# Two sums in a metaformer layer: from accumulating transfers to arithmetic on POOL

## The chip, the cores and the metric

The kernel runs on one core of a Trainium2 chip. The time is device microseconds of one launch; three runs of the kernel before gave 2046.73, 2048.55 and 2054.33 us, a median of 2048.55 us. Engines are named as in the profile: PE multiplies matrices, DVE and ACT do arithmetic on rows of 128 partitions, POOL too, and POOL also issues the transfers whose descriptors software writes; SP issues the loads and stores of main memory.

## The reference, cut to what matters

The input is x of shape (4, 128, 128, 128): four images, 128 channels, 128 x 128 places. Each place is one token of 128 channels.

```python
x = x + _block(_ln_c(x)) + _block(_ln_c(x).transpose(0,1,3,2)).transpose(0,1,3,2)

def _block(...):                      # token by token, so both calls give the same
    t = _ln(t, ln0_g, ln0_b)
    t = t + silu(_ln(t, ln1_g, ln1_b)) @ W_out.T          # attention-like sum
    y2 = _ln(t, ln2_g, ln2_b) @ W_whiten.T
    k  = square(relu(y2 @ W_key.T)) @ W_value.T
    return t + sigmoid(y2 @ W_recep.T) * k

# then, over the tokens t of the new x:
p, i = top_k(softmax(_ln_t(t) @ router_w + router_b), 2)   # of 8 experts
t = t + sum_k p_k * (_ln_t(t) @ expert_w[i_k] + expert_b[i_k])
```

Because the block works on each token alone, the kernel computes it once and doubles it. It computes all eight experts for each token and weighs them with gates of which six are zero.

## The kernel before, in words

The tokens are cut into 128 groups of 512 (four tiles of 128 tokens). The work of a group is spread over a pipeline of eight steps, and in step s the engines work on groups s+2 down to s-7. The order of the instructions in a step is written out by hand, one list per engine, with semaphores between them; there is no planner. `x_in`, `t0` and `y_out` have two buffers; `x_tok`, `t1`, `x1` and `weighted` have four (`UNROLL`), picked by the group's number modulo 4.

What one step does, in the engine lists that matter here:

- **DVE**, in this order: `make_t0` (L775), the low parts of `z3` and `z2` (L785, L800), `gated_kv` (L812), the turn of the logits (L817), the sum `x1` = `gated_kv` + `t1` of group s-3 (L823), statistics and the top two of the router, the mean and variance of the row X1 (L738 and L739 in the form 128x4), the sum `t1` = `att` + `t0` of group s-1 (L860, waits for PE), the statistics of `t1`, then mean and variance of the rows X, T0, T1 together (L738 and L739 in the form 128x12). Then the turn of the finished y of group s-7 into `y_out` (L895), `weigh(0)` (L885), `turn_x` of group s+2 (L745) which writes `x_tok`, its statistics (L729), `weigh(2)`, `weigh(3)` (L885), and `make_centred` of group s+1 (L750).
- **POOL**, in this order: the issue of the first halving of the experts' sum of group s-5 (8 to 4 terms, L936), then the issue of x_tok into t1 of group s-2 (L940), the issue of the last halving of group s-6 (2 to 1), the power and shift of row X1 (L972, L974), the power and shift of the rows X, T0, T1 (L982, L985) that wait for the 128x12 form of L739, the issue of x1 into `weighted` of group s-6 (L940), and the second halving of group s-5 (4 to 2). Small one-element sums (`paced`, L950, L962, L992) stand ahead of the issues and carry the waits.
- **ACT** normalises, makes the silu, the relu and its square, the gate, and weighs expert tile 1.
- **PE** does all products, the turns of tokens to channels, and for the last two groups the sum of the experts as well.

The buffer rule around the change: `turn_x` of group g overwrites the `x_tok` buffer of group g-4, which the sum of x_tok into t1 reads. In step s the DVE turns group s+2, so it waits for the sum of group s-2, which POOL issues in the same step s. These are the two ends of it:

```python
def turn_x(g, q, k):                                   # DVE, L742
    dve.wait_ge(x_loaded[k], load_count(g, k))
    wait_for(dve, carried_ready, g - UNROLL, 16)
```

`t1` with x in it is read by the sum `x1` (L823) of step s+1. The y sum of group s-6 is read by L895 of the next step, and its buffer x1 is written again by L823, which waits for it too.

Of the kernel before, what the change touches and what calls it, by code (L numbers as in the profile page):

```python
# [35 lines left out]
UNROLL = 4  # L36
ACT = mybir.ActivationFunctionType
ALU = mybir.AluOpType
# [27 lines left out]
def metaformer_layer(  # L66
# [38 lines left out]
    with ExitStack() as ctx:  # L105
# [16 lines left out]
        def tiled(t):  # L122
            return t[:].rearrange("p (t c) -> p t c", t=TILES)
# [5 lines left out]
        minus_half = sb("minus_half", [P, 3, TILES])  # L129
# [27 lines left out]
        x_tok = sb("x_tok", [P, UNROLL, TILES, C])  # L157
# [9 lines left out]
        t1 = sb("t1", [P, UNROLL, TILES, C])  # L167
# [8 lines left out]
        x1 = sb("x1", [P, UNROLL, TILES, C])  # L176
# [12 lines left out]
        weighted = sb("weighted", [P, UNROLL, E, TOKENS])  # L189
        paced = sb("paced", [P, 3, UNROLL])  # L190
# [25 lines left out]
        x_tok_ready, z1_ready, silu_ready, z2_ready, z2_hi_ready = (  # L216
            sem(n) for n in ("x_tok_ready", "z1_ready", "silu_ready", "z2_ready", "z2_hi_ready"))
# [25 lines left out]
        def halved(g):  # L243

            return isinstance(g, int) and g == GROUPS - 3
# [5 lines left out]
        def direct(g):  # L251

            return isinstance(g, int) and g >= GROUPS - 2
# [5 lines left out]
        def live(g):  # L259

            return 0 <= g < GROUPS if isinstance(g, int) else True

        def wait_for(eng, semaphore, g, per=1, extra=0):

            if live(g):
                eng.wait_ge(semaphore, count(g, per, extra))
# [412 lines left out]
        def _(dve):  # L679
# [61 lines left out]

            def turn_x(g, q, k):  # L742
                dve.wait_ge(x_loaded[k], load_count(g, k))
                wait_for(dve, carried_ready, g - UNROLL, 16)
                dve.transpose(x_tok[:, q].rearrange("p t (j r) -> p t j r", r=BLOCK), block_order(x_in[:, k, :])).then_inc(x_tok_ready, 1)  # L745

            def make_centred(g, q):
# [20 lines left out]
            def step(s, q):  # L768
# [49 lines left out]

                if live(s - 3):
                    dve.wait_ge(gated_kv_ready, count(s - 3))  # L820
                    wait_for(dve, carried_ready, s - 3, 16)
                    wait_for(dve, y_sum_ready, s - 7, 16)
                    dve.tensor_tensor(x1[:, (q - 3) % UNROLL], tiled(gated_kv), t1[:, (q - 3) % UNROLL], ALU.add).then_inc(x1_ready, 1)  # L823

                wait_for(dve, logits_ready, s - 4)
# [63 lines left out]
                if live(place) and not direct(place):  # L889
                    g = place  # L890
                    slot = g % UNROLL if isinstance(g, int) else (q - 7) % UNROLL
                    wait_for(dve, y_sum_ready, g, 16)
                    if live(place - 2):
                        dve.wait_ge(y_stored[1 - k], load_count(place - 2, 1 - k))
                    dve.transpose(block_order(y_out[:, 1 - k, :]), weighted[:, slot, 0].rearrange("p (t j r) -> p t j r", t=TILES, r=BLOCK)  # L895
                                  ).then_inc(y_ready, 1)
# [21 lines left out]
        @block.gpsimd  # L918
        def _(pool):
            pool.memset(over_c[:], 1.0 / C)  # L920
            pool.memset(less_over_c[:], -1.0 / C).then_inc(fills_ready, 1)
            for e in range(E):
                pool.memset(expert_ids[:, :, e:e + 1], float(e))


            for row, eps in ((X, EPS * EPS_CHANNEL / (1.0 + EPS)), (T1, 4 * EPS), (T0, 4 * EPS), (X1, EPS)):
                pool.memset(eps_rows[:, row, :], eps)
            pool.memset(full_rout[:], 0.0)
            pool.memset(minus_half[:], -0.5).then_inc(constants_ready, 1)
            pool.wait_ge(constants_ready, 1)  # L930

            def step(s, q):
                k = q % SLOTS

                def add_halves(slot, n, done):
                    pool.dma_start(weighted[:, slot, 0:n].rearrange("p e t -> p (e t)"),  # L936
                                   weighted[:, slot, n:2 * n].rearrange("p e t -> p (e t)"), accum_op=ALU.add).then_inc(done, 16)

                def add_tokens(dst, src, done):
                    pool.dma_start(dst, src, accum_op=ALU.add).then_inc(done, 16)  # L940

                if halved(s - 5):
                    pool.wait_ge(paired_ready, TILES)
                    wait_for(pool, quarters_added, s - 6, 16)
                    pool.tensor_tensor(paced[:, 0, q:q + 1], minus_half[:, 0, 0:1], minus_half[:, 0, 0:1], ALU.add)
                    add_halves((q - 5) % UNROLL, 2, quarters_added)
                elif live(s - 5) and not direct(s - 5):
                    wait_weighted(pool, s - 5, SCALAR_TILE)
                    wait_weighted(pool, s - 5, TILES - 1)
                    pool.tensor_tensor(paced[:, 0, q:q + 1], minus_half[:, 0, 0:1], minus_half[:, 0, 0:1], ALU.add)  # L950
                    add_halves((q - 5) % UNROLL, 4, halves_added)

                if live(s - 2):
                    wait_for(pool, z2_ready, s - 2)
                    if live(s + 1):
                        wait_for(pool, x_tok_ready, s + 1)
                    else:
                        wait_for(pool, carried_ready, s - 3, 16)
                if not direct(s - 6):
                    wait_for(pool, quarters_added, s - 6, 16)  # L960
                if live(s - 2) or live(s - 6):
                    pool.tensor_tensor(paced[:, 1, q:q + 1], minus_half[:, 0, 0:1], minus_half[:, 0, 0:1], ALU.add)  # L962
                if live(s - 2):
                    slot = (q - 2) % UNROLL
                    add_tokens(t1[:, slot].rearrange("p t c -> p (t c)"), x_tok[:, slot].rearrange("p t c -> p (t c)"), carried_ready)
                if live(s - 6) and not direct(s - 6):
                    add_halves((q - 6) % UNROLL, 1, experts_added)

                if live(s - 3):
                    wait_for(pool, var_x1_ready, s - 3)  # L970
                    wait_for(pool, z3_ready, s - 4)
                    pool.tensor_tensor(rstd[:, X1], var_eps[:, X1], minus_half[:, 0], ALU.pow).then_inc(rstd_x1_ready, 1)  # L972
                    wait_for(pool, rstd_x1_ready, s - 3)
                    pool.tensor_tensor(shift[:, X1], neg_mean[:, X1], rstd[:, X1], ALU.mult).then_inc(shift_x1_ready, 1)  # L974
                if statistics_rows(s):
                    pool.wait_ge(var_eps_ready, count(s + 1))
                if live(s) or live(s - 1):
                    lo, hi = (X if live(s + 1) else T0 if live(s) else T1), (T1 if live(s - 1) else T0) + 1
                    wait_for(pool, z1_ready, s - 1)
                    wait_for(pool, z2_ready, s - 2)  # L980
                    wait_for(pool, t0_ready, s)
                    pool.tensor_tensor(rstd[:, lo:hi], var_eps[:, lo:hi], minus_half[:, 0:hi - lo], ALU.pow).then_inc(rstd_t_ready, 1)  # L982
                    rows = slice(max(lo, T0), hi)
                    pool.wait_ge(rstd_t_ready, count(s + 1))
                    pool.tensor_tensor(shift[:, rows], neg_mean[:, rows], rstd[:, rows], ALU.mult).then_inc(shift_t_ready, 1)  # L985
                if live(s - 6) and not direct(s - 6):
                    wait_for(pool, experts_added, s - 6, 16)
                    wait_for(pool, y_sum_ready, s - 7, 16)
                if not direct(s - 5) and not halved(s - 5):
                    wait_for(pool, halves_added, s - 5, 16)  # L990
                if live(s - 5) or live(s - 6):
                    pool.tensor_tensor(paced[:, 2, q:q + 1], minus_half[:, 0, 0:1], minus_half[:, 0, 0:1], ALU.add)  # L992
                if live(s - 6) and not direct(s - 6):
                    slot = (q - 6) % UNROLL
                    add_tokens(weighted[:, slot, 0], x1[:, slot].rearrange("p t c -> p (t c)"), y_sum_ready)
                if live(s - 5) and not direct(s - 5) and not halved(s - 5):
                    add_halves((q - 5) % UNROLL, 2, quarters_added)

            pool.wait_ge(var_eps_ready, 1)
            pool.tensor_tensor(rstd[:, X], var_eps[:, X], minus_half[:, 0], ALU.pow).then_inc(rstd_t_ready, 1)  # L1000
            run_steps(pool, step)


# [36 lines left out]
```

## Time and profile before

| what | value |
|---|---|
| runs | 2046.73, 2048.55, 2054.33 us |
| the profiled execution | 2043.71 us, its span 2041.9 us |
| PE busy | 2020.1 us (99%) |
| DVE busy | 1907.4 us (93%) |
| ACT busy | 1833.7 us (90%) |
| POOL busy | 1115.7 us (55%) |
| transfers | 368.24 MB, mean 180 GB/s |

The span is the time between the first and last instruction in the trace; the profiled execution's own time is 1.8 us above it. A busy share is an average over all steps. Issues of transfers by POOL (DMA_DIRECT2D) take time on POOL's own list.

### The profile page before, as it was taken

Reading aid. Unit: us, or ns where it says so; the run is one execution under the profiler, and the core shown is the slowest. Engines: PE = TensorE matmul, PEld = TensorE weight load, DVE = VectorE, ACT = ScalarE, POOL = GpSimd, SP = SyncE. Lnnn points to the kernel's source line nnn. Section 1 sums busy time; section 2 is a strip of 40 time slices with the busy share of each in tenths; the row PEclk is TensorE's granted clock in tenths of the full one; section 3 lists DMA queues with packets and bytes.
Section 4 is the critical chain, followed back from the end, with each engine's and each line's share of the span. In section 5 each row is a group of like instructions: output and inputs, shape, how many; then the busy total and the mean of one; then the engine's idle time right before and its main releaser. Section 6 shows DMA issues by size and latency. Waiting matters only on the chain.

```text
span 2041.9 us, 44399 instructions
## 1 busy us (share of the span) xinstructions
PE 2020.1 (99%) x13464; PEld 1761.1 (86%) x13464; DVE 1907.4 (93%) x6170; ACT 1833.7 (90%) x4484; POOL 1115.7 (55%) x1553
## 2 busy tenths in 40 slices
PE   7999999999999999999999999999999999999999
PEld 6888888888888888888888888888888888888887
DVE  6899999999999999999999999999999999999987
ACT  4999998999999999999999999999999999999995
POOL 2455555565555555555555555555555555555553
PEclk9999999999999999999999999999999999999999
DMA  3499999999999999999999999999999999999997
GB/s 76 94 188 189 184 187 187 189 182 190 184 190 184 190 184 187 189 189 184 185 186 192 183 188 188 189 181 192 184 189 184 193 183 186 185 191 185 181 177 146
DMA packets 240992, 368.24 MB, mean 180 GB/s; under 512 B 27251, under 2 KB 159603, under 8 KB 224756
## 3 DMA queue, kind: packets, MB, share of 16 engines
q0 software_dynamic: 90864, 296.79, 77.5%
q1 hardware_dynamic: 146448, 66.72, 13.8%
q10 hardware_dynamic: 3444, 1.91, 0.4%
q8 instruction: 109, 1.79, 0.3%
q14 instruction: 127, 1.04, 0.1%
HBM read 35.01 MB, written 33.55 MB: 34 GB/s over the span
## 4 chain that ended last, share of the span: by engine, by line
PE 90%; DMA 7%; POOL 1%; ACT 1%; DVE 1%; issue 1%; SPq 0%; POOLq 0%; DVEq 0%; ACTq 0%
PE psum L423 20%; PE psum L352 16%; PE psum L354 16%; PE psum L353 16%; PE psum L388 8%; DMA weighted<-weighted 6%; PE psum L490 5%; PE psum L505 5%; PE psum L445 2%; PE psum L360 1%; DMA t<-x_tok 0%; PE psum L401 0%; POOL weighted L940 0%; ACT z L548 0%; POOL rstd L982 0%
## 5 line engine op out<-in xcount | busy, mean ns | idle before, releaser
L423 PE MATMUL psum<-wvalue,squared 128*128 128x128 f32 x4096 | 499.1, 275 | 1.4 <-ACT squared L614 1.4
L885 DVE TENSOR_TENSOR weighted<-psum,gates 128x1024 f32<-128x1024 f32 x384 | 466.4, 1221 | 28.0 <-PE psum L354 22.9
L423 PEld LDWEIGHTS psum<-wvalue,squared 128*128 128x128 f32 x4096 | 477.4, 192 | 1.6 <-ACT squared L614 1.6
L548 ACT ACTIVATE z<-t,shift,rstd 128x128 f32<-128x128 f32 x1024 | 430.4, 534 | 12.9 <-POOL shift L985 12.9
L936 POOL DMA_DIRECT2D weighted<-weighted x377 | 406.9, 1080 | 35.1 <-issue 35.1
L352 PE MATMUL psum<-exp_hi,z_hi 128*128 128x512 f32 x1024 | 414.8, 405 | 1.0 <-DVE weighted L885 1.0
L354 PE MATMUL psum<-exp_hi,z_lo 128*128 128x512 f32 x1024 | 404.8, 395 | 0.0
L353 PE MATMUL psum<-exp_lo,z_hi 128*128 128x512 f32 x1024 | 403.7, 394 | 0.0
L982 POOL TENSOR_TENSOR rstd<-var_eps,minus_half 128x12 f32<-128x12 f32 (+1 forms) x129 | 290.0, 2248 | 144.7 <-DVE var_eps L739 144.7
L609 ACT ACTIVATE relu<-psum 128x512 f32<-128x512 f32 x512 | 304.1, 594 | 19.3 <-PE psum L354 7.3
L649 ACT ACTIVATE weighted<-psum,gates 128x128 f32<-128x128 f32 x1024 | 278.1, 382 | 38.3 <-PE psum L354 36.9
L614 ACT ACTIVATE squared<-relu 128x512 f32<-128x512 f32 x512 | 307.9, 631 | 0.0
L388 PE MATMUL psum<-ident,z 128*128 128x128 f32 x1536 | 238.1, 278 | 5.8 <-ACT z L548 5.7
L962 POOL TENSOR_TENSOR paced<-minus_half 128x1 f32<-128x1 f32 x132 | 34.4, 262 | 376.9 <-DMA weighted<-weighted 367.6
L354 PEld LDWEIGHTS psum<-exp_hi,z_lo 128*128 128x128 f32 x1024 | 192.9, 188 | 44.9
L352 PEld LDWEIGHTS psum<-exp_hi,z_hi 128*128 128x128 f32 x1024 | 193.4, 189 | 41.4 <-DVE weighted L885 1.6
L353 PEld LDWEIGHTS psum<-exp_lo,z_hi 128*128 128x128 f32 x1024 | 193.4, 189 | 39.3
L388 PEld LDWEIGHTS psum<-ident,z 128*128 128x128 f32 x1536 | 177.3, 141 | 49.2 <-issue 25.6
L548 ACT ACTIVATE z<-x,shift,rstd 128x128 f32<-128x128 f32 x512 | 211.2, 497 | 2.2 <-POOL shift L974 2.2
L352 PE MATMUL psum<-z_hi,mix_hi 128*128 128x512 f32 x512 | 213.1, 416 | 0.0
L353 PE MATMUL psum<-z_lo,mix_hi 128*128 128x512 f32 x512 | 202.4, 395 | 0.0
L354 PE MATMUL psum<-z_hi,mix_lo 128*128 128x512 f32 x512 | 202.4, 395 | 0.0
(99 smaller groups left out, 3655.7 us busy)
## 6 DMA issues: line engine op xcount, KB each, us to landing
weighted<-weighted POOLq DMA_DIRECT2D x125, 1024.0 KB, 9.0
weighted<-weighted POOLq DMA_DIRECT2D x126, 512.0 KB, 5.9
x_in<-in_x SPq DMA_DIRECT2D x512, 64.0 KB, 2.1
t<-x_tok POOLq DMA_DIRECT2D x128, 256.0 KB, 6.2
weighted<-weighted POOLq DMA_DIRECT2D x126, 256.0 KB, 7.2
weighted<-x POOLq DMA_DIRECT2D x126, 256.0 KB, 3.8
out<-y_out SPq DMA_DIRECT2D x504, 64.0 KB, 2.0
raw_exp<-in_expert_w ACTq DMA_DIRECT2D x1, 512.0 KB
```

The costliest lines, as they stand in the source:

```text
L352: pe.matmul(dst, lhs_hi, rhs_hi, start=True, stop=False)
L353: pe.matmul(dst, lhs_hi, rhs_lo, start=False, stop=False)
L354: return pe.matmul(dst, lhs_lo, rhs_hi, start=False, stop=True)
L388: last = pe.transpose(dst[:, i * P:(i + 1) * P], src_tile(i), ident[:])
L423: last = pe.matmul(value[:, t * C:(t + 1) * C], squared[:, j, t * P:(t + 1) * P], wvalue[:, j, :], start=(j == 0), stop=(j == HB - 1))
L548: last = act.activation(dst[:, t, :], src[:, t, :], ACT.Identity, bias=shift[:, row, t:t + 1], scale=rstd[:, row, t:t + 1])
L609: act.activation(relu[:, j, :], hidden[j][:], ACT.Relu).then_inc(relu_ready, 1)
L614: act.activation(squared[:, j - 1, :], relu[:, j - 1, :], ACT.Square).then_inc(squared_ready, 1)
L649: last = act.activation(weighted[:, q, e, t * C:(t + 1) * C], expert_pairs[t % PAIRS][:, e * C:(e + 1) * C], ACT.Copy, scale=gates[:, t, e ...
L885: dve.tensor_tensor(weighted[:, q, :, t * C:(t + 1) * C], expert_pairs[t % PAIRS].rearrange("p (e c) -> p e c", e=E), gates[:, t, :].unsqu ...
L936: pool.dma_start(weighted[:, slot, 0:n].rearrange("p e t -> p (e t)"), weighted[:, slot, n:2 * n].rearrange("p e t -> p (e t)"), accum_op= ...
L982: pool.tensor_tensor(rstd[:, lo:hi], var_eps[:, lo:hi], minus_half[:, 0:hi - lo], ALU.pow).then_inc(rstd_t_ready, 1)
```

## The change

POOL no longer issues the two token transfers. It computes the two sums with `tensor_tensor` on 128x512 elements, both behind the power and shift of the rows X, T0, T1. The waits on `carried_ready` and `y_sum_ready` count by 1 now, not by 16, and stand where they stood. The wait of the sums for each other and for `x_tok_ready` goes. The last halving of group s-6 is still issued ahead of the powers, the second halving of group s-5 still behind the sums.

```diff
             def turn_x(g, q, k):
                 dve.wait_ge(x_loaded[k], load_count(g, k))
-                wait_for(dve, carried_ready, g - UNROLL, 16)
+                wait_for(dve, carried_ready, g - UNROLL)
...
                 if live(s - 3):
                     dve.wait_ge(gated_kv_ready, count(s - 3))
-                    wait_for(dve, carried_ready, s - 3, 16)
-                    wait_for(dve, y_sum_ready, s - 7, 16)
+                    wait_for(dve, carried_ready, s - 3)
+                    wait_for(dve, y_sum_ready, s - 7)
...
-                    wait_for(dve, y_sum_ready, g, 16)
+                    wait_for(dve, y_sum_ready, g)
...
-                def add_tokens(dst, src, done):
-                    pool.dma_start(dst, src, accum_op=ALU.add).then_inc(done, 16)
...
-                if live(s - 2):
-                    wait_for(pool, z2_ready, s - 2)
-                    if live(s + 1):
-                        wait_for(pool, x_tok_ready, s + 1)
-                    else:
-                        wait_for(pool, carried_ready, s - 3, 16)
                 if not direct(s - 6):
                     wait_for(pool, quarters_added, s - 6, 16)
-                if live(s - 2) or live(s - 6):
+                if live(s - 6):
                     pool.tensor_tensor(paced[:, 1, q:q + 1], minus_half[:, 0, 0:1], minus_half[:, 0, 0:1], ALU.add)
-                if live(s - 2):
-                    slot = (q - 2) % UNROLL
-                    add_tokens(t1[:, slot].rearrange("p t c -> p (t c)"), x_tok[:, slot].rearrange("p t c -> p (t c)"), carried_ready)
                 if live(s - 6) and not direct(s - 6):
                     add_halves((q - 6) % UNROLL, 1, experts_added)
...
                     pool.tensor_tensor(shift[:, rows], neg_mean[:, rows], rstd[:, rows], ALU.mult).then_inc(shift_t_ready, 1)
-                if live(s - 6) and not direct(s - 6):
-                    wait_for(pool, experts_added, s - 6, 16)
-                    wait_for(pool, y_sum_ready, s - 7, 16)
-                if not direct(s - 5) and not halved(s - 5):
-                    wait_for(pool, halves_added, s - 5, 16)
-                if live(s - 5) or live(s - 6):
-                    pool.tensor_tensor(paced[:, 2, q:q + 1], minus_half[:, 0, 0:1], minus_half[:, 0, 0:1], ALU.add)
+                if live(s - 2):
+                    slot = (q - 2) % UNROLL
+                    wait_for(pool, z2_ready, s - 2)
+                    pool.tensor_tensor(t1[:, slot], t1[:, slot], x_tok[:, slot], ALU.add).then_inc(carried_ready, 1)
                 if live(s - 6) and not direct(s - 6):
                     slot = (q - 6) % UNROLL
-                    add_tokens(weighted[:, slot, 0], x1[:, slot].rearrange("p t c -> p (t c)"), y_sum_ready)
+                    wait_for(pool, experts_added, s - 6, 16)
+                    pool.tensor_tensor(tiled(weighted[:, slot, 0]), tiled(weighted[:, slot, 0]), x1[:, slot], ALU.add).then_inc(y_sum_ready, 1)
                 if live(s - 5) and not direct(s - 5) and not halved(s - 5):
+                    wait_for(pool, halves_added, s - 5, 16)
+                    pool.tensor_tensor(paced[:, 2, q:q + 1], minus_half[:, 0, 0:1], minus_half[:, 0, 0:1], ALU.add)
                     add_halves((q - 5) % UNROLL, 2, quarters_added)
```

## Rows read from the trace of the kernel before

**Rows 1.** Windows: busy us of each engine, PE's granted clock, DMA share, GB/s.
```profile
500.00:1000.00 500.00, 500.00 (x3342) 436.75 (x3342) 475.71 (x1545) 459.93 (x1126) 280.84 (x387) 1.00 0.95 187
1000.00:1500.00 500.00, 500.00 (x3340) 436.91 (x3339) 475.42 (x1540) 460.04 (x1128) 281.79 (x386) 1.00 0.95 187
```
**Rows 2.** Waits of PE and DVE: us in total, times, longest.
```profile
PE psum L388 <- ACT z L548: 5.7, 4, 3.5
...
DVE t L860 <- PE psum L490: 50.3, 125, 0.9
DVE weighted L885 <- PE psum L354: 22.9, 90, 1.5
DVE x_tok L745 <- DMA t<-x_tok: 16.5, 38, 1.1
```
**Rows 3.** Timeline of DVE, one step: start us, us, line, operation.
```profile
501.44 0.16 DVE L739 SCALAR_TENSOR_TENSOR var_eps<-bn,eps_rows 128x12 f32<-128x12 f32 x1
501.52 0.70 DVE L895 STREAM_TRANSPOSE y_out<-weighted 128x512 f32<-128x512 f32 x1
502.17 1.23 DVE L885 TENSOR_TENSOR weighted<-psum,gates 128x1024 f32<-128x1024 f32 x1
503.31 0.70 DVE L745 STREAM_TRANSPOSE x_tok<-x_in 128x512 f32<-128x512 f32 x1
...
506.29 1.22 DVE L885 TENSOR_TENSOR weighted<-psum,gates 128x1024 f32<-128x1024 f32 x1 [0.18 <-PE psum L354]
...
515.36 0.69 DVE L860 TENSOR_TENSOR t<-psum,t 128x512 f32<-128x512 f32 x1 [0.43 <-PE psum L490]
...
516.99 0.16 DVE L739 SCALAR_TENSOR_TENSOR var_eps<-bn,eps_rows 128x12 f32<-128x12 f32 x1
```
**Rows 4.** Timeline of POOL in the same step.
```profile
501.69 2.27 POOL L982 TENSOR_TENSOR rstd<-var_eps,minus_half 128x12 f32<-128x12 f32 x1 [1.13 <-DVE var_eps L739]
504.03 0.20 POOL L985 TENSOR_TENSOR shift<-neg_mean,rstd 128x8 f32<-128x8 f32 x1
504.40 0.20 POOL L992 TENSOR_TENSOR paced<-minus_half 128x1 f32<-128x1 f32 x1 [0.17 <-DMA weighted<-weighted]
504.58 0.94 POOL L940 DMA_DIRECT2D weighted<-x  x1
505.21 1.20 POOL L936 DMA_DIRECT2D weighted<-weighted  x1
507.67 0.19 POOL L950 TENSOR_TENSOR paced<-minus_half 128x1 f32<-128x1 f32 x1 [1.25 <-DVE weighted L885]
...
511.21 0.18 POOL L962 TENSOR_TENSOR paced<-minus_half 128x1 f32<-128x1 f32 x1 [2.23 <-DMA weighted<-weighted]
...
514.80 1.03 POOL L972 TENSOR_TENSOR rstd<-var_eps,minus_half 128x4 f32<-128x4 f32 x1 [1.40 <-DVE var_eps L739]
```
**Rows 5.** Groups by line and form: count, busy us, mean ns, idle before.
```profile
L982 POOL TENSOR_TENSOR rstd<-var_eps,minus_half 128x12 f32<-128x12 f32 x126 | 285.7, 2267 | 136.8 <-DVE var_eps L739 136.8
L923 POOL MEMSET expert_ids<- 128x8 f32 x8 | 0.4, 112 | 0.0
L920 POOL MEMSET over_c<- 128x128 f32 x1 | 0.2, 205 | 0.3 <-POOLq L1034 0.3
L823 DVE TENSOR_TENSOR x<-gated_kv,t 128x512 f32<-128x512 f32 x128 | 83.0, 649 | 0.0
```
**Rows 6.** Timeline of DVE, a later step.
```profile
1514.56 0.71 DVE L745 STREAM_TRANSPOSE x_tok<-x_in 128x512 f32<-128x512 f32 x1 [0.30 <-DMA t<-x_tok]
...
1526.19 0.69 DVE L860 TENSOR_TENSOR t<-psum,t 128x512 f32<-128x512 f32 x1 [0.42 <-PE psum L490]
1527.84 0.16 DVE L739 SCALAR_TENSOR_TENSOR var_eps<-bn,eps_rows 128x12 f32<-128x12 f32 x1
```
**Rows 7.** Timeline of DVE: first and last steady turn, 122 in all.
```profile
67.72 0.70 DVE L745 STREAM_TRANSPOSE x_tok<-x_in 128x512 f32<-128x512 f32 x1
...
1950.30 0.71 DVE L745 STREAM_TRANSPOSE x_tok<-x_in 128x512 f32<-128x512 f32 x1 [0.60 <-DMA t<-x_tok]
```
**Rows 8.** DMA issues: KB each, us to landing.
```profile
weighted<-weighted POOLq DMA_DIRECT2D x125, 1024.0 KB, 9.0
weighted<-weighted POOLq DMA_DIRECT2D x126, 512.0 KB, 5.9
```
**Rows 9.** Line L745: duration ns minimum, median, maximum over the run.
```profile
L745 DVE STREAM_TRANSPOSE x_tok<-x_in x128: 700/704/714, 6.6 to 1950.3; 128x512 f32<-128x512 f32 x128
```

## The prediction

> **What bounds the kernel now.** I read the windows first, then the waits, then one step of the timeline on each engine. In the middle of the run PE is busy in all 500 us of a window, DVE in 475.7, ACT in 459.9, POOL in 280.8, the granted clock is 1.00 (the upper level, 2.4 GHz), and the DMA engines are 0.95 busy [rows 1]. A busy PE could still hide waits, so the waits come next: the largest of PE against another engine is 5.7 us in the whole run, while DVE waits for PE 50.3 us before the attention sum (125 times) and 22.9 us before its weighing [rows 2]. PE is late, DVE is early: PE sets the pace. The pace is 15.55 us per step (501.44 to 516.99 from one 128x12 variance to the next [rows 3]). DVE is close behind: 475.7 of 500 is 14.8 us of a step, so it has some 0.75 us to spare. That is the number against which the change has to be held.
>
> The DMA engines look like the other bound, but nothing on PE waits for them; of the compute engines only POOL waits long for a transfer (2.23 us before its one-element sum in one step [rows 4]), and POOL is half idle. DVE waits 16.5 us in the whole run for the x transfer [rows 2]. So taking traffic away has almost nothing to give, at most those 16.5 us on an engine that isn't the bound.
>
> **The wait that the change moves.** The DVE's turn of x (L745) in step s overwrites a buffer that the x sum of the same step reads. Before, POOL issued that sum as a transfer ahead of both powers, right behind its wait at 511.21, so some 5.8 us before the next variance at 516.99 [rows 3, 4], and it had nearly always landed when DVE came to the turn: 38 waits of mean 0.43 us in the run [rows 2]. After, the sum stands behind the power of the 128x12 rows, and that power waits for DVE's variance, which is only 1.87 us ahead of the turn in DVE's own list (501.44 to 503.31 [rows 3]). Between the two DVE has just the turn of y and one weighing.
>
> The new chain from the start of the variance, with the step at 501.44 [rows 3, 4]:
> - to the start of the power: 0.25 us (501.44 to 501.69);
> - power and the gap behind it, to the start of the shift: 2.34 us (501.69 to 504.03);
> - the shift: 0.20 us. The sum of x follows it. It waits only for z2 of group s-2, which is done in the step before;
> - the sum of x, 128x512: 1.18 us (below);
> - its release to DVE: 0.07 us, a little under the 0.09 us from the variance's end (501.60) to the power's start.
>
> This is 0.25 + 2.34 + 0.20 + 1.18 + 0.07 = 4.04 us, where DVE now takes 1.87 us. The turn starts 2.17 us later.
>
> **The price of the sum.** The trace has no large sum on POOL. The nearest rows: POOL's fill of 128x8 takes 112 ns and of 128x128 205 ns [rows 5], so 93 ns for 120 elements, 0.78 ns for each in one stream, and 0.11 us fixed. A sum has two reads and a write. With all three at once 512 elements take 0.11 + 512 x 0.78 ns = 0.51 us, the lower bound; the same shape on DVE takes 0.65 us [rows 5]. One after the other they take 0.11 + 3 x 0.40 = 1.31 us, the upper bound, which I widen to 1.45 us, since a loop over two operands has more to do than a fill. If the two reads share a port and the write goes beside them, it is 0.91 us. I take 1.18 us, the middle of 0.91 and 1.45, as I hold the reads in turn for the likelier design on an engine whose one-element sum already takes 0.20 us [rows 4].
>
> The Trainium skill (GPSIMD Engine Reference, Performance versus the Vector engine) gives 4497 ns for a sum over 2048 elements of float32, the two reads taking turns; a quarter of that is an estimate of 1.12 us, with which the sum below would come out 7 us lower. No row of this trace shows such a sum.
>
> **What DVE does with the stall.** It cannot fill it: its list is in order, and the statistics and weighings behind the turn wait with it. From the start of the turn to the next variance DVE takes 503.31 to 516.99 = 13.68 us, of which 0.18 + 0.43 us is waiting for PE [rows 3]: 13.07 us of work. In a later step it is 1514.56 to 1527.84 = 13.28 us less 0.42, so 12.86 us [rows 6]. The two waits for PE go, since PE then waits for DVE's low parts of z2 and z3. So the new period is 4.04 + 13.07 = 17.11 us by the first and 4.04 + 12.86 = 16.90 us by the second; I take 17.01 us. DVE becomes the bound, for 17.01 - 15.55 = 1.46 us more per step.
>
> The number of steps: from the turn at 67.72 to that at 1950.30 there are 1882.6 / 15.55 = 121 periods, 122 turns [rows 7]; the steps before have less work for DVE and room for the wait, and those after have no turn. 122 x 1.46 = 178 us.
>
> **The other edits.**
> - The sum of y (1.18 us, also on POOL) ends some 5.2 us behind the variance. Its reader is L895 of the next step, over 11 us later: nothing. It waits for the last halving, issued before the powers. If that landed late, POOL would hold only the halving behind it.
> - The second halving (L936, 505.21) is then issued at about 506.9 where it was 505.2, 1.7 us later against the variance, while the next first halving waits for a weighing (L950 at 507.67 [rows 4]) that is itself 2.17 us later. With 5.9 us to landing [rows 8] and 1.2 us for each issue POOL is free by about 12.8 us behind the variance. The variance of row X1, for which the power at 514.80 waits, came 13.1 us behind 501.44 and moves to 15.3: 2 us of room, so no loss. POOL's 0.24 us of gap and 0.9 us of issue for each token transfer go, on an engine with room: nothing.
> - DVE's sum x1 waits for the x sum too, in the next step, over 8 us later: nothing.
> - Two transfers fewer leave the DMA engines less busy. The halvings may land sooner, on which only POOL waits: nothing, and below nothing only by the 16.5 us of [rows 2], which turn into the stall above.
> - ACT has 0.08 of its time to spare and gets the longer period as well: nothing.
>
> **The sum.** Made against the profiled execution: 2043.7 + 178 = 2222 us. The median of the runs shown is 4.8 us above that execution, so 2226 us for the runs.
>
> **The rivals.**
> 1. *The sum is quick.* POOL adds at the pace of DVE or near the lower bound, 0.51 to 0.7 us. The stall is then 1.5 to 1.7 us and the time 122 x (0.48 to 0.67) = 59 to 82 us lower: 2144 to 2167 us. For it: the fill's rate if the streams are truly beside each other. Against: the small sums at 0.20 us.
> 2. *DVE and POOL exclude each other.* The sum of y starts when DVE is released for the turn of x. If a reading sum on POOL holds DVE off for its whole length, the turn waits another 1.18 us: 122 x 1.18 = 144 us more, 2370 us. In the trace POOL's powers stand beside DVE's turn of y, which takes 0.70 us both there and for the turn of x behind it [rows 3, 4, 9]; but a power reads only 12 elements, so this says little. The Trainium skill (SBUF — State Buffer, Who interferes with whom) has such a lock, full exclusion for a whole instruction, but for DVE instructions with two inputs in SBUF against a POOL instruction that reads SBUF; both DVE's turns and its statistics have one. By that rule this rival falls, and neither sum costs anything beyond its place.
> 3. *DVE hides the stall; no slower.* PE stays the bound if DVE's turn starts within about 0.6 us (its present waits for PE) of now, so at 2.5 us behind the variance. The shift ends at 2.79 us, before the sum has begun. So it would need a power of well under 1 us where 126 of them have a mean of 2267 ns [rows 5], or DVE work 1.46 of 13 us quicker because the traffic is less. L745 took 700 to 714 ns over the whole run [rows 9], start and middle alike, so traffic does not slow DVE. It decides from 1.46 us on, and would give 2044 to 2049 us, or a few us below if the waits for transfers count.
> 4. *PE's reply to DVE is slow.* DVE's wait for the attention product stays (0.43 us), because PE starts its key products only when DVE's z2_lo is there: 122 x 0.43 = 52 us more, 2278 us. The product that L860 waits for comes right behind them, so some of it may stay.
>
> **How the numbers follow.** The forecast with a sum of 0.8 to 1.45 us and up to all of rival 4: 0.78 (2175 to 2290 us). Rival 1: 0.10. Rival 2: 0.07. Rival 3: 0.04, of it 0.02 a small gain. The rest, 0.01, goes above. Low end 2140 us, with rival 1 in it; high end 2280 us, which leaves out rival 2 and the top of rival 4. A difference under 0.5% is about what cannot be told from no change. Faster 0.02, same 0.03, slower 0.95.
>
> **What would show it.** In the profile after: (a) the waits have a row DVE x_tok L745 released by POOL's sum of t1, over 120 times, near 2.1 us each, 250 us in all; (b) from the 128x12 variance to the turn it is 4.0 us; (c) POOL's 128x512 sum takes 1.18 us; (d) the period is 17.0 us, PE shows waits on DVE's z_lo, and its own waits for it sum to well over 100 us; (e) DVE's wait for the attention product is gone or under 0.2 us; (f) the DMA share is near 0.7 to 0.8. The prediction is wrong if the turn of x does not wait, or waits less than 0.7 us, or if PE shows no waits; then my reading of the order of `carried_ready` or of DVE's room is at fault.

## The result

The changed kernel takes 2239.17 us (median of four runs, 2237.61 to 2241.54) against 2048.53 us: a ratio of 1.0934, 95% interval 1.0917 to 1.095. It is slower by 191 us. The forecast was 2226 us. The profiled execution took 2237.61 us with a span of 2235.8 us.

The windows of the kernel after, in the form of [rows 1] (the window's length, then the busy us of PE, PE's weight loads, DVE, ACT and POOL, then the granted clock, the DMA share, GB/s):

```profile
500.00:1000.00 500.00, 462.80 (x3045) 395.68 (x3045) 429.49 (x1398) 414.07 (x1022) 270.33 (x351) 1.00 0.69 139
1000.00:1500.00 500.00, 461.17 (x3032) 393.58 (x3031) 429.20 (x1399) 411.52 (x1016) 270.18 (x351) 1.00 0.69 139
```

No engine is full any more: PE fell from 500 to 463 of 500 us, DVE from 476 to 429, the DMA engines from 0.95 to 0.69 at the same clock. When every engine is less busy and the kernel is slower, engines wait for each other in a ring. The waits name it (who waited, for whom, us in total, times, longest), to be held beside [rows 2]:

```profile
DVE x_tok L745 <- POOL t L977: 276.2, 124, 4.0
PE psum L388 <- DVE z_lo L785: 156.7, 122, 1.6
DVE t L860 <- PE psum L490: 21.6, 126, 0.9
```

The turn of x now waits 124 times, 2.23 us each, for POOL's sum; in [rows 2] it waited 38 times, 16.5 us in all. PE, which waited 5.7 us at most for another engine before [rows 2], waits 122 times for DVE's low part of z3. DVE's own wait for the attention product fell from 50.3 to 21.6 us. One step of DVE, beside [rows 3]:

```profile
1008.15 0.17 DVE L739 SCALAR_TENSOR_TENSOR var_eps<-bn,eps_rows 128x12 f32<-128x12 f32 x1
1008.23 0.71 DVE L895 STREAM_TRANSPOSE y_out<-weighted 128x512 f32<-128x512 f32 x1
1008.89 1.23 DVE L885 TENSOR_TENSOR weighted<-psum,gates 128x1024 f32<-128x1024 f32 x1
1012.32 0.71 DVE L745 STREAM_TRANSPOSE x_tok<-x_in 128x512 f32<-128x512 f32 x1 [2.21 <-POOL t L977]
...
1023.66 0.69 DVE L860 TENSOR_TENSOR t<-psum,t 128x512 f32<-128x512 f32 x1 [0.15 <-PE psum L490]
1025.29 0.16 DVE L739 SCALAR_TENSOR_TENSOR var_eps<-bn,eps_rows 128x12 f32<-128x12 f32 x1
```

And POOL in the same step, beside [rows 4]:

```profile
1008.40 2.27 POOL L970 TENSOR_TENSOR rstd<-var_eps,minus_half 128x12 f32<-128x12 f32 x1 [0.84 <-DVE var_eps L739]
1010.74 0.20 POOL L973 TENSOR_TENSOR shift<-neg_mean,rstd 128x8 f32<-128x8 f32 x1
1010.90 1.31 POOL L977 TENSOR_TENSOR t<-t,x_tok 128x512 f32<-128x512 f32 x1
1012.16 1.30 POOL L981 TENSOR_TENSOR weighted<-weighted,x 128x512 f32<-128x512 f32 x1
```

Read together: variance at 1008.15, power at 1008.40, shift at 1010.74, sum from 1010.90 to 1012.21, turn at 1012.32. That is 4.17 us from the variance to the turn, and 12.97 us from the turn to the next variance, 17.14 us in all, where a step took 15.55 us before [rows 3].

### The profile page after: what moved, and what is told of

Same layout as the page of the kernel before. It is cut to its first block, busy times and chain, and to the rows that moved or that the text cites. A ratio compares the mean times of both kernels' runs of the same rounds, so it can differ in the third digit from the quotient of the medians.

```text
span 2235.8 us, 44137 instructions
## 1 busy us (share of the span) xinstructions
PE 2057.2 (92%) x13464; PEld 1754.9 (78%) x13464; DVE 1898.2 (85%) x6170; ACT 1818.8 (81%) x4484; POOL 1182.3 (53%) x1545
## 4 chain that ended last, share of the span: by engine, by line
DVE 40%; PE 29%; POOL 21%; issue 9%; ACT 1%; DMA 0%; DVEq 0%; SPq 0%; ACTq 0%
POOL rstd L970 13%; DVE weighted L885 12%; PE psum L352 7%; POOL t L977 7%; DVE bn L729 7%; DVE centred L750 6%; PE psum L354 6%; PE psum L353 6%; PE psum L490 5%; DVE t L775 5%; DVE x_tok L745 4%; PE psum L388 4%; DVE z_lo L785 3%; DVE one_hot L864 1%; POOL shift L973 1%
## 5 line engine op out<-in xcount | busy, mean ns | idle before, releaser
L885 DVE TENSOR_TENSOR weighted<-psum,gates 128x1024 f32<-128x1024 f32 x384 | 456.7, 1216 | 8.4 <-PE psum L354 8.1
L960 POOL TENSOR_TENSOR rstd<-var_eps,minus_half 128x4 f32<-128x4 f32 x128 | 132.1, 1032 | 451.3 <-DVE var_eps L739 451.3
L936 POOL DMA_DIRECT2D weighted<-weighted x377 | 332.8, 883 | 35.2 <-issue 34.8
L588 ACT ACTIVATE z_full<-psum 128x512 f32<-128x512 f32 x128 | 76.5, 598 | 317.6 <-DVE z_lo L800 317.6
L745 DVE STREAM_TRANSPOSE x_tok<-x_in 128x512 f32<-128x512 f32 x128 | 91.1, 711 | 282.9 <-POOL t L977 276.2
L352 PE MATMUL psum<-z_hi,mix_hi 128*128 128x512 f32 x512 | 228.7, 447 | 0.0
```

What stands on the lines that cost most here:

```text
L352: pe.matmul(dst, lhs_hi, rhs_hi, start=True, stop=False)
L885: dve.tensor_tensor(weighted[:, q, :, t * C:(t + 1) * C], expert_pairs[t % PAIRS].rearrange("p (e c) -> p e c", e=E), gates[:, t, :].unsqu ...
```

## The experiments

Theory at the start: the whole loss is DVE's wait for the x sum, which stands behind a power that waits for DVE itself. Rival: POOL's arithmetic slows DVE's instructions while both use SBUF (the on-chip memory that holds the tiles), or the second halving, issued later, costs something.

### One more buffer for x_tok

```diff
-        x_tok = sb("x_tok", [P, UNROLL, TILES, C])
+        x_tok = sb("x_tok", [P, X_BUFFERS, TILES, C])      # X_BUFFERS = 5
...
-                wait_for(dve, carried_ready, g - UNROLL)
+                wait_for(dve, carried_ready, g - X_BUFFERS)
```

All uses of x_tok pick their buffer by the group's number modulo 5.

> x_tok has five buffers in place of four, so the turn of group s+2 overwrites the buffer of group s-3, whose sum POOL made in the step before; both sums stay on POOL behind the powers. Theory (the wait of DVE's turn for the x sum is the whole loss): the wait goes, PE is the bound again with 15.55 us per step, 2045 us, within 10 us. Rival 1 (POOL's reads hold DVE off, or POOL's later halvings cost something): the place and length of both sums on POOL are unchanged, so the loss of 190 us stays in large part, over 2120 us. If DVE's instructions beside the sums are longer, DVE's mean durations show it.

Measured: 2044.12 us, ratio to the kernel before 0.9976 (0.9965 to 0.9988). The whole loss is gone with both sums where they were. POOL's x sum and DVE's work beside it, by line and form (busy us, mean ns; lines lie one lower in this kernel):

```profile
L751 DVE SCALAR_TENSOR_TENSOR centred<-x_tok,neg_mean,g_row 128x128 f32<-128x128 f32 x512 | 146.9, 349 | 3.3 <-POOL rstd L971 2.3 <-POOL rstd L989 1.0
L746 DVE STREAM_TRANSPOSE x_tok<-x_in 128x512 f32<-128x512 f32 x128 | 89.8, 701 | 7.0 <-DMA x_in<-in_x 7.0
L978 POOL TENSOR_TENSOR t<-t,x_tok 128x512 f32<-128x512 f32 x128 | 166.9, 1304 | 0.0
```

The sum takes 1304 ns as in the changed kernel and the turn waits for nothing but the first load. So the loss was the wait for the buffer. POOL's work counted only by its length inside that wait, not by anything it did to DVE beside it.

### Each sum alone

`x_sum_only` is the changed kernel with the y sum as a transfer again; `y_sum_only` is the kernel before with only the y sum on POOL.

```diff
-                    pool.tensor_tensor(tiled(weighted[:, slot, 0]), tiled(weighted[:, slot, 0]), x1[:, slot], ALU.add).then_inc(y_sum_ready, 1)
+                    add_tokens(weighted[:, slot, 0], x1[:, slot].rearrange("p t c -> p (t c)"), y_sum_ready)      # x_sum_only
```

> POOL makes the x sum behind its powers, the y sum is an accumulating transfer as before. Theory: the same wait of the turn for the x sum, 4.17 us behind the variance, the same period of 17.14 us: 2239 us, within 10 us. Rival (the two sums share the loss, or the y sum holds DVE off): about half the loss, near 2145 us.

> The x sum is an accumulating transfer ahead of the powers as before, POOL makes the y sum behind them. Theory: no reader of the y sum is near, PE is the bound: 2048 us, within 10 us. Rival (shared loss, or POOL's reads hold DVE off): 2090 to 2145 us.

Measured: 2238.18 us for the x sum alone (ratio 1.0926, 1.0904 to 1.0948), 2044.19 us for the y sum alone (0.9979, 0.9969 to 0.9988). The x sum carries all of the loss. In its trace the same wait stands, 276.0 us over 124 times.

### The x sum ahead of the powers

```diff
+                if live(s - 2):
+                    slot = (q - 2) % UNROLL
+                    wait_for(pool, z2_ready, s - 2)
+                    pool.tensor_tensor(t1[:, slot], t1[:, slot], x_tok[:, slot], ALU.add).then_inc(carried_ready, 1)
                 if not direct(s - 6):
                     wait_for(pool, quarters_added, s - 6, 16)
```

(and the same four lines taken from behind the shift)

> Both sums stay POOL's arithmetic, but the x sum stands at the head of the step, behind the issue of the first halving and ahead of the wait for the second one. It ends some 7 us ahead of the next 128x12 variance, so the turn never waits. Theory: 2046 us, within 10 us, as PE has no more to gain. Rival (DVE and POOL exclude each other where both read two operands of SBUF): the sum now lies beside DVE's make_centred and make_t0, eight instructions of 0.34 us with two inputs in SBUF; DVE would lose up to 1.3 us per step, of which some 0.7 is cover, so 0.6 us x 122 = 75 us: about 2120 us, and L750 or L775 longer than 344 ns in the mean.

Measured: 2236.42 us, ratio 1.092 (1.0901 to 1.0938). What I expected by the theory fails: the turn's wait is gone, and the time is as bad as with it. For the changed kernel the theory stands by `five_buffers`; what falls is that without the wait the sum costs nothing wherever it stands. The rival was right in kind and too small in size (2120 us). DVE by line and form, and POOL's sum, in this kernel; the first two lines are those of the kernel before:

```profile
L750 DVE SCALAR_TENSOR_TENSOR centred<-x_tok,neg_mean,g_row 128x128 f32<-128x128 f32 x512 | 144.7, 344 | 3.2 <-POOL rstd L982 2.3 <-POOL rstd L1000 0.9
L775 DVE SCALAR_TENSOR_TENSOR t<-centred,rstd,b_row 128x128 f32<-128x128 f32 x512 | 145.8, 347 | 4.4
...
L750 DVE SCALAR_TENSOR_TENSOR centred<-x_tok,neg_mean,g_row 128x128 f32<-128x128 f32 x512 | 334.4, 715 | 2.5 <-POOL rstd L974 1.9 <-POOL rstd L988 0.6
L775 DVE SCALAR_TENSOR_TENSOR t<-centred,rstd,b_row 128x128 f32<-128x128 f32 x512 | 179.5, 412 | 4.4
L745 DVE STREAM_TRANSPOSE x_tok<-x_in 128x512 f32<-128x512 f32 x128 | 89.8, 701 | 8.0 <-DMA x_in<-in_x 8.0
L953 POOL TENSOR_TENSOR t<-t,x_tok 128x512 f32<-128x512 f32 x128 | 200.6, 1567 | 9.4 <-ACT z L548 9.4
```

L750 was 144.7 us busy in the kernel before and L775 145.8; here they are 334.4 and 179.5. That is 223 us more, 1.75 us per step, on instructions whose code did not change. A step of the timeline shows it:

```profile
1014.10 3.00 DVE L750 SCALAR_TENSOR_TENSOR centred<-x_tok,neg_mean,g_row 128x128 f32<-128x128 f32 x4
...
1015.38 1.57 POOL L953 TENSOR_TENSOR t<-t,x_tok 128x512 f32<-128x512 f32 x1
```

Four DVE instructions that take 1.13 us elsewhere take 3.00 us beside the sum; the longest single L750 of the run is 2231 ns, the median 345. So DVE is busy by the profile (486 of 500 us), and part of that time it makes no headway. Of the 0.75 us that DVE had to spare per step only some 0.2 us helps at this place: its wait for the attention product falls from 50.3 to 22.7 us in the run, but the one before the weighings, which stand ahead of L750, does not (22.9 and 30.3 us). With the 16.5 us for the x transfer gone, that is 223.4 - 27.6 + 7.4 - 16.5 = 186.7 us, where the spans differ by 192.5. This is a second cost of arithmetic on POOL, which the changed kernel escaped by its place. The next runs ask what it depends on.

### The x sum at two other places

`x_mid`: behind the issue of the last halving, ahead of the power of row X1. `x_between`: between the two powers, ahead of the wait for the 128x12 variance. The same four lines are moved.

> The x sum stands behind the issue of the last halving and ahead of the power of row X1, some 2 to 3 us later in the step than in x_ahead. There DVE is at its statistics and its top-two search, one operand of SBUF each, with the small L839 (two operands) the only one it could hold. Theory (a POOL sum and a DVE instruction with two operands in SBUF exclude each other, and only those): L750 is back at 344 ns, L839 or its neighbours may grow by up to 0.6 us, which DVE's room takes: 2045 to 2060 us. Rival (a POOL sum outside the stall slows DVE wherever it stands, or the queue order behind the halvings does it): near 2236 us again.

> The x sum stands between the two powers, ahead of the wait for the 128x12 variance. POOL is free there about 1.1 us and the sum takes 1.3. Theory of exclusion: it lies beside L864, L874 and the 128x12 L739, all with two operands in SBUF; one of them is held for up to 0.6 us and the variance comes later by that, which DVE's room nearly takes: 2045 to 2070 us, with L874 or L739 longer in the mean. Rival (no exclusion, only the order counts): no DVE instruction longer, power 0.2 us later, 2046 us.

Measured: `x_mid` 2095.83 us (ratio 1.0229, 1.0212 to 1.0246), `x_between` 2043.89 us (0.9983, 0.997 to 0.9996). For `x_mid` I had named the wrong neighbour: POOL reached the sum a little earlier, when DVE was at L823, a sum with both operands in SBUF. DVE groups of `x_mid`:

```profile
L823 DVE TENSOR_TENSOR x<-gated_kv,t 128x512 f32<-128x512 f32 x128 | 233.3, 1822 | 0.0
L750 DVE SCALAR_TENSOR_TENSOR centred<-x_tok,neg_mean,g_row 128x128 f32<-128x128 f32 x512 | 144.9, 346 | 2.2 <-POOL rstd L974 1.9 <-POOL rstd L988 0.3
```

L823 goes from 649 ns [rows 5] to 1822 ns and L750 is back at 346 ns. L823 costs DVE 1.17 us more per step, 0.42 us more than it had to spare; over 124 steps that is 52 us, and the loss is 48 us. In `x_between` the one that grows is L874, also with two operands in SBUF; the first line is that of the kernel before:

```profile
L874 DVE TENSOR_TENSOR gates<-one_hot 128x32 f32<-128x32 f32 x128 | 22.0, 172 | 0.1
...
L874 DVE TENSOR_TENSOR gates<-one_hot 128x32 f32<-128x32 f32 x128 | 89.9, 702 | 0.1
L729 DVE BATCH_NORM_STATS2 bn<-t 128x6 f32<-128x256 f32 x512 | 196.4, 425 | 0.2
```

L874 costs 0.53 us more per step, within the 0.75 us that DVE had to spare, and the kernel is no slower. The statistics, which run under the first part of the same sum, keep their 425 ns. The victim changes with the place, and each time it is an instruction with both operands in SBUF.

### What of POOL's instruction does it

At the place of `x_ahead`, another instruction in place of the x sum:

```diff
-                    pool.tensor_tensor(t1[:, slot], t1[:, slot], x_tok[:, slot], ALU.add).then_inc(carried_ready, 1)
+                    pool.memset(scratch[:, 0], 0.0)                                              # ahead_write
+                    pool.memset(scratch[:, 1], 0.0).then_inc(carried_ready, 1)
...
+                    pool.tensor_copy(tiled(scratch[:, 0]), x_tok[:, slot]).then_inc(carried_ready, 1)   # ahead_copy
...
+                    for t in range(TILES):                                                       # ahead_split
+                        last = pool.tensor_tensor(t1[:, slot, t], t1[:, slot, t], x_tok[:, slot, t], ALU.add)
+                    last.then_inc(carried_ready, 1)
```

> As x_ahead, at the same place beside DVE's L750, but POOL writes 512 zeros twice into a scratch tile instead of the x sum: two instructions that read nothing from SBUF, 1.0 to 1.1 us together. x is left out of t1. Theory (it is POOL's reads that exclude DVE's second operand): L750 stays at 344 ns, 2046 us. Rival (any POOL instruction of this length holds DVE off): L750 near 600 ns and 2130 us or more.

> As x_ahead, but POOL copies x_tok into a scratch tile, one read instead of two, an estimated 0.6 to 0.9 us. x is left out of t1. Theory (reads exclude, for as long as the instruction lasts): L750 is held for the length of the copy; by the rate of x_ahead (1.87 us lost for a sum of 1.57) DVE loses 0.7 to 1.1 us per step, less some 0.3 us of room that x_ahead showed: 2095 to 2145 us, L750 mean 520 to 620 ns. Rival (only a POOL instruction with two reads excludes): L750 at 344 ns, 2046 us.

> As x_ahead, but the x sum is four instructions of 128x128 in place of one of 128x512; nothing is left out. Theory (the holding lasts for a whole instruction, and POOL and DVE each run when the other is done): the same reads must pass, so DVE still loses near 1.5 us in a step, spread over several of its instructions in place of one of 2.2 us: 2200 to 2260 us. Rival (short POOL instructions fit between DVE's, or share): clearly less, 2046 to 2120 us.

Measured: two fills 2042.56 us (ratio 0.9985, 0.9973 to 0.9998), a copy 2112.33 us (1.0317, 1.027 to 1.0363), four short sums 2132.22 us (1.0414, 1.037 to 1.0458). The fills (lines one lower):

```profile
L751 DVE SCALAR_TENSOR_TENSOR centred<-x_tok,neg_mean,g_row 128x128 f32<-128x128 f32 x512 | 144.8, 345 | 3.3 <-POOL rstd L976 2.2 <-POOL rstd L990 1.0
L955 POOL MEMSET scratch<- 128x512 f32 x128 | 106.3, 830 | 0.0
```

The copy:

```profile
L776 DVE SCALAR_TENSOR_TENSOR t<-centred,rstd,b_row 128x128 f32<-128x128 f32 x512 | 205.7, 460 | 4.4
L751 DVE SCALAR_TENSOR_TENSOR centred<-x_tok,neg_mean,g_row 128x128 f32<-128x128 f32 x512 | 183.3, 421 | 2.5 <-POOL rstd L975 1.9 <-POOL rstd L989 0.6
L954 POOL COPY scratch<-x_tok 128x512 f32<-128x512 f32 x128 | 115.9, 906 | 9.3 <-ACT z L549 9.3
```

Four short sums:

```profile
L775 DVE SCALAR_TENSOR_TENSOR t<-centred,rstd,b_row 128x128 f32<-128x128 f32 x512 | 234.6, 516 | 4.4
L750 DVE SCALAR_TENSOR_TENSOR centred<-x_tok,neg_mean,g_row 128x128 f32<-128x128 f32 x512 | 173.5, 401 | 3.1 <-POOL rstd L976 2.1 <-POOL rstd L990 1.0
L954 POOL TENSOR_TENSOR t<-t,x_tok 128x128 f32<-128x128 f32 x512 | 288.7, 909 | 9.3 <-ACT z L548 9.3
```

Here 290.5 us is what L750 and L775 take together in the kernel before. A POOL instruction that only writes costs DVE nothing. A copy, with one read, costs it (183.3 + 205.7 - 290.5) / 128 = 0.77 us per step for 0.91 us on POOL; the sum costs 1.75 us for 1.57 us. Cut in four, the sum costs DVE (173.5 + 234.6 - 290.5) / 128 = 0.92 us, where I had expected near 1.5, and the time is 68 us below the range that I gave. The likely reading is that short instructions take turns and POOL then pays a part (a piece has a mean of 909 ns in the records, four in a row 2.29 us in a step at 1001.52, against 1.57 us in one); no run separates this from other readings.

The Trainium skill (SBUF — State Buffer, Who interferes with whom) says that a DVE instruction with two SBUF inputs contends with a POOL instruction that reads SBUF and not with one that only writes, and that one input does not contend. These runs agree on each count: 649 to 1822 ns with two inputs, 345 ns beside the fills, 425 ns for the statistics. The same page (section SBUF: two separate sides) also says that whichever starts first keeps the interface for its whole instruction. The trace agrees in `x_between` and leaves it open in `x_mid`:

```profile
1014.49 1.30 POOL L966 TENSOR_TENSOR t<-t,x_tok 128x512 f32<-128x512 f32 x1
1015.07 0.77 DVE L874 TENSOR_TENSOR gates<-one_hot 128x32 f32<-128x32 f32 x1
...
1008.48 2.18 DVE L823 TENSOR_TENSOR x<-gated_kv,t 128x512 f32<-128x512 f32 x1
1008.52 1.58 POOL L960 TENSOR_TENSOR t<-t,x_tok 128x512 f32<-128x512 f32 x1
```

In `x_between` (above) the sum starts 0.58 us ahead of L874, which ends at 1015.84, just behind the sum's end at 1015.79. In `x_mid` (below) DVE has the earlier start by 40 ns and still loses. Which of the two was first can't be read from such starts. In both, and in `x_ahead` (1017.10 against 1016.95), the held instruction ends only behind the sum.

### Length and order of the late sum

`tiny_x` is the changed kernel with an x sum of 128x1 elements, `swapped` the changed kernel with y ahead of x.

```diff
-                    pool.tensor_tensor(t1[:, slot], t1[:, slot], x_tok[:, slot], ALU.add).then_inc(carried_ready, 1)
+                    pool.tensor_tensor(t1[:, slot, 0, 0:1], t1[:, slot, 0, 0:1], x_tok[:, slot, 0, 0:1], ALU.add).then_inc(carried_ready, 1)   # tiny_x
```

> The x sum stays behind both powers but covers one element per partition instead of 512, so most of x is left out of t1. Theory (the stall is place plus length): the sum goes from 1.30 to 0.20 us, the turn comes 3.07 us behind the variance, the period falls from 17.14 to 16.04 us: 124 x 1.10 = 136 us less, 2103 us. So the place alone would cost some 60 us. Rival (the loss is all in the length of the sum): 2048 us.

> The two sums change places: y first, then x, both behind the powers. Theory: the turn waits for both, 1.29 us more in each of 124 steps: 160 us more, 2399 us. Rival (the loss is from the sum of y beside DVE, or from POOL's whole load): unchanged, 2239 us.

Measured: `tiny_x` 2105.57 us (ratio 1.028, 1.0259 to 1.03), `swapped` 2506.14 us (1.2235, 1.2211 to 1.226). The first is within 3 us of its expectation: of the 191 us, 57 are the place behind the power and 134 the length of the sum. The second is 107 us above its expectation. PE's timeline of `swapped` shows where that is, one step, then the start of each of the next three:

```profile
1005.80 0.63 PE L388 MATMUL psum<-ident,z 128*128 128x128 f32 x4 [2.40 <-DVE z_lo L785]
1006.30 0.80 PE L352 MATMUL psum<-z_hi,mix_hi 128*128 128x512 f32 x1
1006.90 0.63 PE L353 MATMUL psum<-z_lo,mix_hi 128*128 128x512 f32 x1
...
1010.05 0.39 PE L352 MATMUL psum<-z_hi,mix_hi 128*128 128x512 f32 x1
...
1025.59 0.63 PE L388 MATMUL psum<-ident,z 128*128 128x128 f32 x4 [2.40 <-DVE z_lo L785]
1045.46 0.63 PE L388 MATMUL psum<-ident,z 128*128 128x128 f32 x4 [2.40 <-DVE z_lo L785]
1063.83 0.63 PE L388 MATMUL psum<-ident,z 128*128 128x128 f32 x4 [2.40 <-DVE z_lo L785]
```

and windows of it, in the columns of [rows 1]:

```profile
1004.00:1006.00 2.00, 0.20 (x2) 0.23 (x3) 2.00 (x6) 0.00 (x0) 1.39 (x3) 1.00 0.76 164
1006.50:1009.50 3.00, 3.00 (x8) 2.32 (x9) 3.00 (x16) 1.88 (x4) 0.00 (x0) 0.50 1.09 218
1010.00:1012.00 2.00, 2.00 (x16) 1.83 (x16) 0.50 (x4) 2.00 (x6) 1.24 (x2) 1.00 0.79 136
1046.00:1049.50 3.50, 3.50 (x18) 2.77 (x18) 3.50 (x21) 3.42 (x8) 0.00 (x0) 1.00 0.93 187
```

PE sat idle 2.40 us, then the granted clock was 0.50, the lower of its two levels (1.2 GHz), for some 3.4 us, and the products came every 0.43 us where they come every 0.23 us at 1.00. They stand ahead of the attention product, so DVE's wait for it rose to 1.14 us in that step, from 0.15 in the changed kernel, and to 124.8 us in the run, from 21.6: 103 us, close to the excess over the expectation. The clock does not fall in every step. From 1045.46 on, after the same wait of 2.40 us, it stays at 1.00, and that step takes 18.37 us where the two ahead of it, each with a fall, take 19.79 and 19.87. Of the 119 steps of the run that begin with this wait, 39 have no fall and take 18.38 us in the mean, close to the 17.14 + 1.29 = 18.43 us that I had expected; 80 have one and take 19.84 us. That is 1.46 us for each fall and 117 us in the run. What decides whether a step has a fall, no run here shows. In the changed kernel PE's wait of 1.3 us in a step was followed by no fall.

## Why the prediction was right, and the terms that were off

By its own steps:

- **What bounds.** PE set the pace and DVE had some 0.75 us to spare. `x_between`, which costs DVE 0.53 us per step and nothing in time, and `x_mid`, whose loss is what lies above 0.75 us, bear the room out. It is no fixed sum, though: in `x_ahead` some 0.2 us of it could be used.
- **The chain.** Predicted 0.25 + 2.34 + 0.20 + 1.18 + 0.07 = 4.04 us. Measured 0.25 + 2.34 + 0.16 + 1.31 + 0.11 = 4.17 us, turn behind variance.
- **The price of the sum.** This is the term that was mis-sized: 1.18 us taken, 1.304 us measured in the mean over 128 sums. The reading "both operands in turn, the write beside them" was too low. The value worked out for all three streams in turn, 1.31 us, meets it, but by luck as far as the runs show. By the same working a copy would take 0.91 us with its read and write in turn and 0.51 us with both at once; in a step of `ahead_copy` it ends 0.62 us behind the end of the issue ahead of it (1007.11 to 1007.73), nearer the second, though its own record of 0.91 us begins before that issue's ends. The rate of the fills was a fair base: the two fills of 128x512 in a step of `ahead_write` have records of 0.83 and 0.84 us that overlap, and end 1.01 us behind the issue's end (1006.97 to 1007.98), 0.51 us each as extended from the small fills. It is the step from a fill to a sum of two operands that the rows could not give. The estimate of 1.12 us from the Trainium skill (GPSIMD Engine Reference, Performance versus the Vector engine) was further off.
- **DVE's work behind the turn.** Predicted 12.97 us in the mean with no wait left in it. Measured 12.97 us too, but of it 0.15 us is the wait for PE's reply, part of rival 4, and 12.82 us is work. Two misses of 0.15 us cancel here, which is luck. The period was 17.14 us for a forecast of 17.01, all of the difference from the chain.
- **The sum.** 122 x 1.59 = 194 us on 2043.7 gives 2238 us, the time of the profiled execution (2237.61). The 13 us by which the median of the runs is above the forecast are the 16 us of the longer period, less about 3 us, since the median stood only 1.6 us above the profiled execution after and 4.8 before.
- **The other edits at nothing.** `y_sum_only` shows it for the y sum, `five_buffers` for both sums, the later halving and the lost transfers together.
- **The inner range.** It does not follow from its terms: a sum of 1.45 us adds 0.27 x 122 = 33 us and all of rival 4 52 us to 2226 us, which is 2311 us and not 2290. The measured time lies well inside both.
- **The signs.** (a) 124 waits of 2.23 us, 276 us; (b) 4.17 us; (c) 1.30 us, not 1.18; (d) 17.14 us and 157 us of PE's waits; (e) 0.15 us in a step; (f) 0.69, a little below the range.

The rivals: (1) a quick sum is out by (c). (2) DVE and POOL excluding each other is out for this kernel: beside the y sum the turn takes 711 ns in the mean (706 before) and its statistics 425 (430 before). The mechanism is real all the same. The powers say little about it, as I wrote, but the plainer reason is that DVE's instructions beside the 128x12 power (L895, L885, L745) have at most one operand in SBUF. I gave the mechanism a price only for a place where it does not act; at the place of `x_ahead` the theory without it missed by 190 us. (3) DVE hiding the stall is out. (4) was there at a third of its size, 0.15 of 0.43 us.

What gained: `five_buffers`, `y_sum_only` and `x_between` are each 0.2% faster than the kernel before, with intervals that exclude no change narrowly, and all three 195 us faster than the changed one. PE stays full in all of them (500 of 500 us in the same windows), so taking traffic away (the DMA share is 0.77 in `five_buffers`, 0.95 before) had little to give. Where those 3 to 4 us come from was not tested.

## What to carry to other kernels

Before moving an instruction, ask which buffer it frees and who overwrites that buffer in the same step; here one more buffer was worth 195 us. When an instruction stands behind one that waits for engine A, and A in turn waits for it, the two engines form a loop: add up the chain from A's instruction to its release, and hold it against what A has to do in between and what it has to spare. When arithmetic goes to POOL, look at what DVE does at that time: in these runs a DVE instruction with two operands in SBUF was held up beside a POOL instruction that reads SBUF (0.65 us became 1.82), and the profile calls it busy, so look for means that grow in lines that were not edited.

## What the hardware showed that was not expected

- A sum of 128x512 on POOL takes 1.30 us, twice DVE's 0.65 us. The 1.57 us of `x_ahead` and `x_mid` is that same sum as far as the records tell: it follows the issue of a transfer at once, and its record begins 0.26 us before the issue's ends (1015.38 against 1015.64 in `x_ahead`).
- Beside it a DVE instruction with two operands in SBUF grows from 0.34 us to up to 2.23 us, or from 0.65 to 1.82 us in the mean, and ends only behind the sum; beside fills it does not grow.
- After a wait of PE of 2.40 us the granted clock was 0.50 for some 3.4 us in 80 of 119 steps of `swapped`, while waits of 1.3 us in the changed kernel were followed by no fall. So a stall can cost more than its length: each fall made the step 1.46 us longer, 117 us in the run.
